# Seven PSUM banks for the dense units, scales loaded first, and a different order of the first pass, in a fused feed-forward, attention and feed-forward kernel

## The chip, the core and the metric

The kernel runs on one core of a Trainium2 chip. Work is done by five engines that each take their own instructions in order and meet only at semaphores: TensorE (PE: matmuls and transposes into PSUM), VectorE (DVE), ScalarE (ACT), GpSimd (POOL) and SyncE (SP, here only the issuer of most DMAs). The metric is the time of one execution in microseconds on the device; lower is better. Three runs of the kernel before gave 1437.31, 1438.16 and 1445.57 us, median 1438.16.

## What is computed

```python
def _layernorm(x, axis=-1, eps=1e-05):
    m = jnp.mean(x, axis=axis, keepdims=True)
    v = jnp.var(x, axis=axis, keepdims=True)
    return (x - m) / jnp.sqrt(v + eps)

x = x + 0.5 * ffn(layernorm(x), w1, s1, w2, s2, w3, s3)
x = x + attention(layernorm(x), wq, wk, wv, wo)          # 32 heads of 16, causal, rotary
x = x + 0.5 * ffn(layernorm(x), w1, s1, w2, s2, w3, s3)

# ffn: W = dequant(w, s); w holds packed int32 bytes, two signed 4-bit values each,
#      s one f32 scale for each group of 64 values
a = x @ W1.T ; b = x @ W3.T ; h = silu(a) * b ; y = h @ W2.T
```

x is 2 x 1024 tokens of 512 channels in f32; the hidden width is 1376; both feed-forward stages share their weights.

## The kernel before

**Tiling.** The 2048 tokens are cut into four chunks of 512. A pass is one stage on one chunk; `PASSES` names 16 of them: first feed-forward (`f1`), query/key/value (`q`), output projection (`o`), second feed-forward (`f2`). Between the `q` passes and the `o` passes lies the attention, with a schedule of its own. Products of f32 are made of three matmuls on high and low halves (`xh`, `xl`; the halves of a weight in `slot`; the halves of h in `gs`).

**Units.** A pass is a list of units, and TensorE's part of a unit fills one PSUM bank of 128 x 512 f32. The units named in the prediction are:
- `unpack w, part`: VectorE takes the two nibbles of packed weights apart (L1084, L1086), ScalarE converts to float (L1273), GpSimd multiplies by the scales (L975), giving `deq`. w is 0, 1, 2 for w1, w3, w2.
- `prep w, ht`: four transposes of `deq` into a bank (L1456; L1463 for w2), read out by ScalarE as high half (L1288) and by VectorE as low half (L1127) of `slot`. ht is a tile of 128 hidden units, 0 to 10. `deq` has two buffers for each of w1 and w3.
- `stat`, `var`, `norm`, `turn`: mean and variance of 128 rows (L1100, L1101, L1106; the power -1/2 on GpSimd, L996, gives `rstd`), normalised rows `xn` (L1116, two buffers), four transposes (L1478) read out as `xh` (ScalarE, L1277) and `xl` (VectorE, L1122). "Turned rows" are these.
- `a ht`, `b ht`: 12 matmuls of 512 columns each (L1433). ScalarE makes `th` of `a` (L1303), VectorE `ub` (L1132) and with `b` the product `gb` (L1141), ScalarE and GpSimd split it into `gs` (L1328, L980).
- `y group, t`: sums of 9 to 12 matmuls (L1503) over a group of ht (0 to 3, 4 to 7, 8 to 10), added to `y` by VectorE (L1151).
- `qk`, `v`, `o`: projections, 12 matmuls each (L1433); `qk` is followed by rotations on VectorE (L1165, L1166, L1172, L1173) and GpSimd (L985, L986, L991).

**Order.** `stream()` writes out one list of all units, `ITEMS`. Every engine walks the same list and does its own part of each unit, so the list is the order of each queue, and an engine that waits holds up all that stands behind. `first_pass_units()` writes the first pass, in which the weights are prepared between the units of chunk 0: `follows` hangs preparations and unpackings on units. `with_turns()` hangs the statistics, norms and turns of the next chunk on the units of this pass, from the unit whose number `TURNS_AFTER` gives (a turn counts as a unit, a preparation does not).

**Banks.** Unit number n uses bank n % 3 (`BANKS` = 3), and `unit()` makes TensorE wait until unit n-3 was read out (`f_free` counts units read out, in order). Banks 3 to 6 of `fb` serve the attention only: `bank_ring()` deals them out, and the first score units that run ahead beside the last dense units use 3 to 6 too. Bank 8 is `po`. In the last sums (`last_sums`) TensorE does most of the first three sums before the last tile of `gs` is ready, and the fourth whole at the end.

**Loads.** SP issues, in program order: packed w1 and w3 tiles 0 and 1, the scales of w1 (40 KB, then 3 KB), those of w3, the rest of packed w1 and w3, packed w2 and its scales, chunk 1 of x, the rotary table. The rows of chunk 0 are loaded by ScalarE's queue at the same time. GpSimd's first product waits for both scale loads of its weight.

## Time and profile before

| | before |
|---|---|
| runs | 1437.31, 1438.16, 1445.57 us |
| profiled execution, its own time and span | 1438.66 us, 1436.9 us |
| TensorE busy | 1393.1 us, 9220 matmuls |
| VectorE, ScalarE, GpSimd busy | 806.3, 513.5, 415.3 us |
| chain that ended last | 86% TensorE, 5% VectorE |
| DMA | 270.66 MB, 188 GB/s mean |

The profile is of one execution. Busy times count compute instructions only. "Idle before" in a row is the time in which the engine stood still just before it, and the name behind the arrow is what ended that. `x12` in a timeline row is the number of instructions merged into it. The granted clock is given as a share of full speed, which is 2.4 GHz; TensorE's lower level is 1.2 GHz.

### The profile page before, as it was taken

To read this page: it belongs to the slowest core of one execution; us is meant where nothing else is said; L and a number is where in the kernel's file an instruction comes from. 1 tells how busy PE (TensorE), PEld (TensorE's weight loads), DVE (VectorE), ACT (ScalarE), POOL (GpSimd) and SP (SyncE) were. 2 spreads that over 40 slices of the span, in tenths; PEclk is the share of its full clock that TensorE was granted. 3 is DMA by queue.
4 is the path that set the end of the run, shared out by engine and by line. 5 is a ranking of instruction groups with operands and counts; after the bars stand their busy time and mean duration, and the time that the engine had idled before them with its cause. 6 is when DMAs were issued, how large, how long until landed. Compare 5 with 4: busy or idle time off the path is not lost.

```text
span 1436.9 us, 23251 instructions
## 1 busy us (share of the span) xinstructions
PE 1393.1 (97%) x9220; PEld 994.1 (69%) x9220; DVE 806.3 (56%) x1424; ACT 513.5 (36%) x749; POOL 415.3 (29%) x490
## 2 busy tenths in 40 slices
PE   5899999999999999999999999999999999999999
PEld 4677878778888877555455455454687888888887
DVE  5764444552533286589898898895442232443222
ACT  3452221111211110477777767777311121111110
POOL 3441112763111271723322322341221131121111
PEclk9999999999999999799999999999999999999999
DMA  7336986777575685834334346322056667645653
GB/s 267 147 147 263 337 319 244 288 275 238 192 255 212 206 293 181 243 93 112 93 74 112 91 104 145 87 66 91 12 213 229 234 241 245 247 180 189 247 197 126
DMA packets 78155, 270.66 MB, mean 188 GB/s; under 512 B 14624, under 2 KB 26592, under 8 KB 56544
## 3 DMA queue, kind: packets, MB, share of 16 engines
q1 hardware_dynamic: 58272, 225.90, 45.7%
q0 software_dynamic: 9984, 25.44, 6.9%
q10 hardware_dynamic: 9792, 17.83, 3.7%
q8 instruction: 75, 1.23, 0.4%
q14 instruction: 32, 0.26, 0.1%
HBM read 204.11 MB, written 64.49 MB: 187 GB/s over the span
## 4 chain that ended last, share of the span: by engine, by line
PE 86%; DVE 5%; ACT 2%; POOL 2%; issue 2%; ACTq 1%; DMA 1%; POOLq 0%; DVEq 0%
PE fb L1433 41%; PE fb L1503 16%; PE po L1635 10%; PE fb L1591 7%; PE fb L1617 6%; PE fb L1556 3%; DVE max_half L1213 2%; PE fb L1478 1%; ACTq L1348 1%; POOL gs L991 1%; DMA slot<-slots_scratch 1%; PE fb L1576 1%; ACT probs L1373 1%; DVE xn L1116 0%; DVE slot L1127 0%
## 5 line engine op out<-in xcount | busy, mean ns | idle before, releaser
L1433 PE MATMUL fb<-xh,slot 128*128 128x512 f32 (+1 forms) x1664 | 530.6, 393 | 10.2 <-DVE xl L1122 3.2
L1433 PEld LDWEIGHTS fb<-xh,slot 128*128 128x128 f32 (+1 forms) x1664 | 309.7, 186 | 83.7 <-DVE ub L1132 4.6
L1433 PE MATMUL fb<-xl,slot 128*128 128x512 f32 (+1 forms) x832 | 324.6, 390 | 0.0
L1373 ACT ACTIVATE probs<-fb 128x1024 f32<-128x1024 f32 (+1 forms) x276 | 253.0, 940 | 103.0 <-PE fb L1556 62.6
L1213 DVE TENSOR_REDUCE max_half<-fb 128x1 f32<-128x512 f32 (+2 forms) x448 | 261.0, 642 | 34.0 <-PE fb L1591 25.0
L980 POOL TENSOR_TENSOR gs<-gb,gs 128x512 fp32r<-128x512 f32 (+1 forms) x88 | 113.5, 1290 | 531.2 <-ACT gs L1328 531.1
L1503 PE MATMUL fb<-slot,gs 128*128 128x512 f32 (+1 forms) x1020 | 243.8, 394 | 3.4 <-DVE slot L1127 3.4
L1503 PEld LDWEIGHTS fb<-slot,gs 128*128 128x128 f32 (+1 forms) x1020 | 188.5, 188 | 49.0 <-issue 4.4
L1303 ACT ACTIVATE th<-fb 128x512 f32<-128x512 f32 (+1 forms) x88 | 52.5, 596 | 422.6 <-PE fb L1433 417.7
L1433 PEld LDWEIGHTS fb<-xl,slot 128*128 128x128 f32 (+1 forms) x832 | 155.1, 186 | 33.0
L1132 DVE SCALAR_TENSOR_TENSOR ub<-th,fb 128x512 f32<-128x512 f32 (+1 forms) x88 | 60.5, 687 | 205.4 <-ACT th L1303 205.4
L1635 PE MATMUL po<-probs,vq 128*17 128x512 f32 (+3 forms) x1536 | 158.8, 501 | 4.2 <-ACT probs L1373 4.0
L1151 DVE SCALAR_TENSOR_TENSOR y<-fb,y 128x512 f32<-128x512 f32 x96 | 66.1, 690 | 127.5 <-PE fb L1503 121.7
L1617 PE MATMUL fb<-qs,ks 50*128 50x512 f32 (+3 forms) x528 | 120.5, 400 | 3.6 <-DVE gb L1173 1.4
L1141 DVE TENSOR_TENSOR gb<-ub,fb 128x512 f32<-128x512 f32 (+1 forms) x88 | 60.4, 687 | 102.7 <-PE fb L1433 102.3
L1556 PE MATMUL fb<-edge,pick 64*128 64x64 bf16 (+1 forms) x1792 | 111.9, 200 | 0.0
L1213 DVE TENSOR_REDUCE rowmax<-fb 128x2 f32<-128x256 f32 (+2 forms) x192 | 103.4, 594 | 12.2 <-PE fb L1556 9.5
L1591 PE MATMUL fb<-ks,qs 48*128 48x512 f32 (+3 forms) x528 | 107.7, 414 | 1.1 <-ACT probs L1373 0.4
L1591 PEld LDWEIGHTS fb<-ks,qs 48*128 48x128 f32 x528 | 52.3, 189 | 74.2 <-issue 67.7
L1617 PEld LDWEIGHTS fb<-qs,ks 50*128 50x128 f32 x528 | 63.1, 192 | 27.1 <-DVE max_half L1213 10.2
L1433 PE MATMUL fb<-slot,xh 128*128 128x512 f32 x256 | 80.2, 394 | 1.3 <-DVE xl L1122 1.1
L1556 PEld LDWEIGHTS fb<-edge,pick 64*128 64x128 bf16 x1792 | 57.2, 96 | 34.3 <-issue 18.8
(92 smaller groups left out, 1256.8 us busy)
## 6 DMA issues: line engine op xcount, KB each, us to landing
slot<-slots_scratch SPq DMA_DIRECT2D x141, 1024.0 KB, 5.7
slots_scratch<-slot SPq DMA_DIRECT2D x17, 1024.0 KB, 3.9
slots_scratch<-stage SPq DMA_DIRECT2D x8, 1024.0 KB, 10.4
o_scratch<-osb POOLq DMA_DIRECT2D x32, 256.0 KB, 3.4
ks<-kh_scratch SPq DMA_DIRECT2D x44, 128.0 KB, 6.1
qs<-qh_scratch POOLq DMA_DIRECT2D x88, 64.0 KB, 2.5
v_scratch<-va SPq DMA_DIRECT2D x16, 272.0 KB, 2.1
vq<-v_scratch POOLq DMA_DIRECT2D x16, 272.0 KB, 7.4
```

What stands on the lines that cost most here:

```text
L980: nc.gpsimd.tensor_tensor(g[0:n, 1, :], gb[k % 2][0:n, :], g[0:n, 0, :].bitcast(F32), ALU.subtract).then_inc(gl_ok, 1)
L1132: nc.vector.scalar_tensor_tensor(out=ub[k % 2][0:r, :], in0=th[k % 2][0:r, :], scalar=1.0, in1=bank(u)[0:r, :], op0=ALU.add, op1=ALU.mult) ...
L1141: nc.vector.tensor_tensor(gb[k % 2][0:r, :], ub[k % 2][0:r, :], bank(u)[0:r, :], ALU.mult).then_inc(f_free, 1)
L1151: nc.vector.scalar_tensor_tensor(out=y[c % 2][:, t, :], in0=bank(u)[:, :], scalar=0.25, in1=y[c % 2][:, t, :], op0=ALU.mult, op1=ALU.add). ...
L1213: nc.vector.tensor_reduce(to, scores, AX.X, ALU.max).then_inc(mx_ok, 1)
L1373: nc.scalar.activation(pr[g % 2][:, 2 * pair:2 * pair + 2, 0:width], banks[:, a:a + 2, 0:width], ACT.Exp, scale=SCALE).then_inc(ex_ok, 1)
L1433: last = nc.tensor.matmul(bank, w, x, start=i == 0, stop=i == len(pairs) - 1)
L1503: last = nc.tensor.matmul(bank(u)[:, :], h, v, start=ht == hts[0] and part == 0, stop=ht == hts[-1] and part == 2)
L1556: return nc.tensor.matmul(cols, pick[i][part][at, :], edge[i][at, :].unsqueeze(1).broadcast_to([ROWS, cols.shape[1], ROWS]), start=False, ...
L1591: last[x] = nc.tensor.matmul(outs[x][:, n, :], qs[q % RINGQ][at, i // HQ, p, i % HQ * P:(i % HQ + 1) * P], ks[q % RINGQ][at, p, half * HAL ...
L1617: last = nc.tensor.matmul(step_bank(g, pair, x)[:, to:to + width], ks[q % RINGQ][at, pair, j * P:(j + 1) * P], qs[q % RINGQ][at, half, pai ...
L1635: last = nc.tensor.matmul(po[32 * h:32 * h + ONES, HALF - width:HALF], vq[q % 2][:, j, h, :], pr[g % 2][:, h, at:at + width], start=j == 0 ...
```

## The change

`dense_banks()` gives each dense unit one of seven banks, in rotation, up to the first unit that may run beside the attention's score units (`BESIDE`); from there to the last `q` unit three banks as before; and seven again from the first `o` unit (`FIRST_AFTER`). TensorE waits for the last user of its bank, whichever it was. Score units that take banks 3 to 6 for the first time wait for their last dense user. The last sums now do most of all four sums ahead. Twenty matmuls of the identity with itself, into bank 6, stand first on TensorE. The scales of w1 and w3 are issued each ahead of its packed tiles; their tails go with the packed rest. In the first pass `prep 1 0` stands before the norms, the four norms before the four turns, `unpack 1 1` behind them; the preparations of w2 come one unit earlier where two stood behind `b`; the statistics, norms and turns of chunk 1 hang on unit 22 and later instead of 8 and later.

```diff
@@ -91,8 +92,8 @@
     out = [("unpack", 0, 0), ("unpack", 0, 1), ("unpack", 1, 0)] + [("stat", 0, t) for t in range(CT)] + [
-        ("var", 0), ("prep", 0, 0), ("unpack", 1, 1)] + [("norm", 0, t) for t in range(CT)] + [
-        ("turn", 0, 0), ("prep", 1, 0), ("turn", 0, 1), ("turn", 0, 2), ("turn", 0, 3), ("unpack", 0, 2), ("unpack", 1, 2)]
+        ("var", 0), ("prep", 0, 0), ("prep", 1, 0)] + [("norm", 0, t) for t in range(CT)] + [
+        ("turn", 0, t) for t in range(CT)] + [("unpack", 1, 1), ("unpack", 0, 2), ("unpack", 1, 2)]
@@ -104,7 +105,7 @@
     for ht in (0, 4):
-        for k, unit in enumerate([("b", ht + 3), ("a", ht + 4), ("b", ht + 4), ("b", ht + 4)]):
+        for k, unit in enumerate([("a", ht + 3), ("b", ht + 3), ("a", ht + 4), ("b", ht + 4)]):
@@ -142,7 +143,7 @@
-TURNS_AFTER = {0: 8, 1: 16, 2: 8, 3: 1, 4: 14, 5: 14, 6: 8, 9: 0, 10: 9, 12: 4, 14: 21}
+TURNS_AFTER = {0: 22, 1: 16, 2: 8, 3: 1, 4: 14, 5: 14, 6: 8, 9: 0, 10: 9, 12: 4, 14: 21}
@@ -458,6 +459,30 @@
+FIRST_AFTER = N["o", PASS["o", 0], 0]
+BESIDE = min(N[ITEMS[i]] for kind, _, items in SCHEDULE if kind == "pre" for i in items if ITEMS[i] in N) - RING + BANKS
+
+
+def dense_banks():
+    of, old, last = [], [], {}
+    at = 0
+    for n in range(len(PE_UNITS)):
+        if n in (BESIDE, FIRST_AFTER):
+            at = 0
+        count = BANKS if BESIDE <= n < FIRST_AFTER else RING
+        of.append(at % count)
+        at += 1
+        old.append(last.get(of[n]))
+        last[of[n]] = n
+    return of, old
+
+
+DENSE_BANK, DENSE_BEFORE = dense_banks()
+DENSE_LAST = {i: max(n for n in range(FIRST_AFTER) if DENSE_BANK[n] == i) for i in range(RING)}
@@ -776,13 +799,12 @@
                 for w in range(2):
+                    load_scales(w, 0, HT - 1, scales_in[w])
                     load_packed(w, 0, 2, first_in[w])
-                for w in range(2):
-                    load_scales(w, 0, HT - 1)
-                    load_scales(w, HT - 1, HT)
                 for w in range(2):
                     load_packed(w, 2, HT - 1, rest_in[w])
                     load_packed(w, HT - 1, HT, rest_in[w])
+                    load_scales(w, HT - 1, HT, rest_in[w])
@@ -970,7 +992,9 @@
-                            pool.wait_ge(scales_in[u[1]], 32 if u[1] < 2 else 16)
+                            pool.wait_ge(scales_in[u[1]], 16)
+                        if u[1] < 2 and u[2] == HT - 1:
+                            pool.wait_ge(rest_in[u[1]], 48)
@@ -1077,7 +1101,7 @@
-                            dve.wait_ge(rest_in[w], 32)
+                            dve.wait_ge(rest_in[w], 48)
@@ -1441,8 +1465,8 @@
-                    if n >= BANKS:
-                        pe.wait_ge(f_free, n - BANKS + 1)
+                    if DENSE_BEFORE[n] is not None:
+                        pe.wait_ge(f_free, DENSE_BEFORE[n] + 1)
@@ -1539,15 +1563,14 @@
-                        for to in range(BANKS):
-                            pe.wait_ge(f_free, N["y", m, group, to] - BANKS + 1)
+                        for to in range(CT):
+                            pe.wait_ge(f_free, DENSE_BEFORE[N["y", m, group, to]] + 1)
...
-                    whole = t >= BANKS
-                    pairs = products(t, hts if whole else hts[-1:])
+                    pairs = products(t, hts[-1:])
...
@@ -1565,6 +1588,8 @@
+                    elif BANK_OF[key][x] >= BANKS:
+                        pe.wait_ge(f_free, DENSE_LAST[BANK_OF[key][x]] + 1)
@@ -1639,6 +1664,8 @@
                 pe.wait_ge(ident_ok, 1)
+                for _ in range(WARM):
+                    nc.tensor.matmul(banks[:, RING - 1, 0:P], ident[:, :], ident[:, :], start=True, stop=True)
```

Line numbers of the kernel after are 22 to 29 higher. On VectorE, from the last statistic of chunk 0 on, the order before is (`slot` is a weight's low half, `xl` a turned row's, `deq` an unpacking):

```order
L1106 TENSOR_SCALAR var<-moments 128x4
L1127 TENSOR_TENSOR slot<-fb,slot 128x512
L1084 TENSOR_SCALAR deq<-packed 128x4x64
L1086 TENSOR_SCALAR deq<-packed 128x4x64
L1116 TENSOR_SCALAR xn<-y,moments,rstd 128x512 x4
L1122 TENSOR_TENSOR xl<-fb,xh 128x4x128
L1127 TENSOR_TENSOR slot<-fb,slot 128x512
L1122 TENSOR_TENSOR xl<-fb,xh 128x4x128 x3
L1084 TENSOR_SCALAR deq<-packed 128x4x64
```

and of the change:

```order
L1130 TENSOR_SCALAR var<-moments 128x4
L1151 TENSOR_TENSOR slot<-fb,slot 128x512 x2
L1140 TENSOR_SCALAR xn<-y,moments,rstd 128x512 x4
L1146 TENSOR_TENSOR xl<-fb,xh 128x4x128 x4
L1108 TENSOR_SCALAR deq<-packed 128x4x64
```

Both low halves now stand ahead of the norms, and the unpacking that stood between them follows the turned rows.

On TensorE, from the end of `b 4` in the first pass to the third sum, the order before is (L1463 a preparation of w2, L1456 one of w1 or w3, L1503 a sum, L1478 a turn of chunk 1):

```order
L1463 MATMUL fb<-ident,deq 128x128 x8
L1503 MATMUL fb<-slot,gs 128x512 x12
L1456 MATMUL fb<-ident,deq 128x128 x4
L1503 MATMUL fb<-slot,gs 128x512 x12
L1478 MATMUL fb<-ident,xn 128x128 x4
L1456 MATMUL fb<-ident,deq 128x128 x4
L1503 MATMUL fb<-slot,gs 128x512 x12
```

and of the change:

```order
L1487 MATMUL fb<-ident,deq 128x128 x4
L1527 MATMUL fb<-slot,gs 128x512 x12
L1480 MATMUL fb<-ident,deq 128x128 x4
L1527 MATMUL fb<-slot,gs 128x512 x12
L1480 MATMUL fb<-ident,deq 128x128 x4
L1527 MATMUL fb<-slot,gs 128x512 x12
```

One preparation instead of two stands between `b 4` and the first sum (the other three stand behind `a 3`, `b 3` and `a 4`), and no turn stands among the sums.

## Rows read from the trace of the kernel before

**Rows 1.** The page: span, and the granted clock in 40 slices

```profile
span 1436.9 us, 23251 instructions
PEclk9999999999999999799999999999999999999999
```

**Rows 2.** Timeline, 0 to 21 us: start, length, engine and line, [idle before <- releaser]

```profile
4.43 0.29 DVE L1084 TENSOR_SCALAR deq<-packed 128x256 int32<-128x256 int32 x1 [1.78 <-DMA packed<-in_w]
...
6.57 0.69 DVE L1100 BATCH_NORM_STATS2 stats<-y 128x6 f32<-128x512 f32 x1
...
8.61 3.04 POOL L975 TENSOR_TENSOR deq<-deq,scales 128x512 f32<-128x512 f32 x3 [7.01 <-DMA scales<-in_s]
...
11.61 1.07 POOL L996 TENSOR_TENSOR rstd<-var,minus_half 128x4 f32<-128x4 f32 x1
...
12.72 1.00 DVE L1116 TENSOR_SCALAR xn<-y,moments,rstd 128x512 f32<-128x512 f32 x2
...
17.38 1.97 PE L1478 MATMUL fb<-ident,xn 128*128 128x128 f32 x8 [1.24 <-DVE xl L1122]
```

**Rows 3.** Waits of TensorE, 26 to 110 us: total us, times, longest

```profile
PE fb L1503 <- DVE slot L1127: 3.4, 2, 1.7
PE fb L1433 <- DVE slot L1127: 1.7, 2, 0.8
PE fb L1456 <- DVE ub L1132: 1.3, 1, 1.3
PE fb L1433 <- DVE xl L1122: 0.9, 1, 0.9
PE fb L1456 <- DVE y L1151: 0.6, 1, 0.6
PE fb L1433 <- DVE ub L1132: 0.5, 1, 0.5
PE fb L1463 <- DVE ub L1132: 0.5, 1, 0.5
```

**Rows 4.** Busy time by stretch: length, then PE, PEld, DVE, ACT, POOL, granted clock

```profile
110.00:272.00 162.00, 160.40 (x757) 129.77 (x756) 78.59 (x130) 37.62 (x72) 38.86 (x31) 1.00 0.79 292
272.00:330.00 58.00, 54.16 (x241) 43.36 (x240) 27.00 (x46) 10.38 (x19) 38.18 (x54) 1.00 0.79 283
330.00:544.00 214.00, 213.14 (x990) 170.78 (x988) 96.51 (x161) 35.11 (x61) 64.86 (x67) 1.00 0.68 231
```

**Rows 5.** DMA: SP's queue 7 to 8 us, one scale load, packed loads, an issue

```profile
q1 hardware_dynamic: 1438, 0.05, 80.9%
...
scales<-in_s SPq DMA_DIRECT2D x1, 40.0 KB, 6.3
...
packed<-in_w SPq DMA_DIRECT2D x2, 256.0 KB, 4.2
...
3.81 3.56 SPq L741 DMA_DIRECT2D scales<-in_s  x1
```

**Rows 6.** The page, costliest groups: the plain f32 product of the attention

```profile
L1635 PE MATMUL po<-probs,vq 128*17 128x512 f32 (+3 forms) x1536 | 158.8, 501 | 4.2 <-ACT probs L1373 4.0
```

**Rows 7.** Chain that ended last, in order of time: the first two units

```profile
20.81 4.47 PE fb L1433 x12
...
26.67 3.02 PE fb L1433 x12
```

**Rows 8.** Timeline of the first pass, VectorE and ScalarE, 43 to 63 us

```profile
43.54 0.69 DVE L1100 BATCH_NORM_STATS2 stats<-y 128x6 f32<-128x512 f32 x1
...
44.36 0.66 DVE L1127 TENSOR_TENSOR slot<-fb,slot 128x512 fp32r<-128x512 f32 x1
...
61.34 1.10 ACT L1288 ACTIVATE slot<-fb 128x512 fp32r<-128x512 f32 x1
...
62.47 1.06 DVE L1127 TENSOR_TENSOR slot<-fb,slot 128x512 fp32r<-128x512 f32 x1 [0.30 <-ACT slot L1288]
```

**Rows 9.** Timeline of TensorE, 270 to 320 us

```profile
273.94 0.73 PE L1433 MATMUL fb<-slot,xh 128*128 128x512 f32 x2 [1.14 <-DVE xl L1122]
...
317.25 0.47 PE L1433 MATMUL fb<-xh,slot 128*128 128x512 f32 x1 [0.82 <-DVE xl L1122]
```

**Rows 10.** Busy time by stretch, columns as in rows 4: start of the attention

```profile
590.00:610.00 20.00, 19.37 (x133) 9.31 (x133) 11.88 (x21) 10.96 (x16) 15.87 (x24) 0.57 0.82 187
```

More of the change, by code:

```diff
@@ L55 @@
 PIECES = 4
+WARM = 20
 W2_ROWS = [(0, 4), (10, 15), (21, 26), (32, 37), (4, 10), (15, 21), (26, 32), (37, 43)]
@@ L598, in build @@
         banks = ctx.enter_context(nc.psum_tensor("fb", [P, RING, CHUNK], F32))
-        fb = [banks[:, i, :] for i in range(BANKS)]
         po = ctx.enter_context(nc.psum_tensor("po", [P, HALF], F32))
@@ L633, in build @@
         sums_in, inverted, inv_out = sem("sums_in"), sem("inverted"), sem("inv_out")
-        FIRST_AFTER = N["o", PASS["o", 0], 0]
         RING_X = LAST_X[PASS["q", 2]]
@@ L639, in bank @@
         def bank(u):
-            return fb[N[u] % BANKS]
+            return banks[:, DENSE_BANK[N[u]], :]
         def score_bank(u, x=0):
@@ L736, in load_packed, with load_scales @@
                                  src.rearrange("(t p r) c -> p t (r c)", p=n, r=4)).then_inc(done, 16)
-                def load_scales(w, lo, hi):
+                def load_scales(w, lo, hi, done):
                     n = hidden_rows(hi - 1)
@@ L741, in load_scales @@
                     sp.dma_start(scales[w][0:n, 4 * lo:4 * hi, :].rearrange("p (t r) s -> p t (r s)", r=4),
-                                 src.rearrange("(t p g) -> p t g", p=n, g=8)).then_inc(scales_in[w], 16)
+                                 src.rearrange("(t p g) -> p t g", p=n, g=8)).then_inc(done, 16)
                 def keys(q):
@@ L1546, in last_sums @@
                         pe.wait_ge(gl_ok, NUMBER["b", m, hts[-1]] + 1)
-                    whole = t >= BANKS
-                    pairs = products(t, hts if whole else hts[-1:])
+                    pairs = products(t, hts[-1:])
                     for i, (w, x) in enumerate(pairs):
-                        last = nc.tensor.matmul(bank(u)[:, :], w, x, start=whole and i == 0, stop=i == len(pairs) - 1)
+                        last = nc.tensor.matmul(bank(u)[:, :], w, x, start=False, stop=i == len(pairs) - 1)
                     last.then_inc(f_ok, 1)
```

## The prediction

> **What bounds the kernel now.** I read the busy times first, then what TensorE waited for, then its idle time stretch by stretch, and last the timeline of the stretches with idle time. TensorE runs at 97% and is the engine that sets the end, so only two things can move the time: its idle time and its clock. The span of 1436.9 us [rows 1] belongs to a run of 1438.66 us, 0.5 us above the median of the three runs, 1438.16.
>
> The idle time lies in few places. Until 9.80 us TensorE does nothing; it waits for GpSimd, which waited 7.01 us for the scales [rows 2]. Rows are then normalised and turned, and the first unit `a` of the first chunk starts at 20.81 us. From there to 110 us the waits sum to 8.9 us [rows 3]. The reader is to see two kinds. A wait on `ub` or `y` is a bank wait: with three banks unit n waits until unit n-3 has been read out. A wait on `slot` or `xl` is for an operand, which no number of banks removes. Later TensorE idles 1.60, 3.84 and 0.86 us in the three stretches from 110 to 544 us [rows 4]. The attention (544 to 1020 us) is not touched, and nothing after it shows a bank wait.
>
> **The start.** Before, the two packed loads land by 4.4 and about 6.1 us, VectorE gets to its statistics at 6.57, GpSimd's three scale products run from 8.61 to 11.65 because the scales come late, `rstd` queues behind them and the first norm starts at 12.72 [rows 2]. Now the order on SP's queue is scales, packed, scales, packed. Between 7 and 8 us SP's queue moved 1438 packets, nearly all of them scales, in 80.9% of 16 engines [rows 5]: 16 x 0.809 / 1438 = 9 ns each. One scale load is 128 x 10 rows, so 1280 packets, 0.7 us alone and about 1.3 us beside the rows of x on ScalarE's queue. So packed 0 lands near 5.6 us, and packed 1, which has two scale loads ahead of it, near 8.2. VectorE works in order: unpack 00, 01, then 10, then four statistics. Unpack 10 now waits until 8.2, statistics end at 8.6 + 4 x 0.83 = 11.9, `rstd` finds GpSimd free and takes 1.07 us, and two `slot` halves stand ahead of the norms: first norm at 13.5, that is 0.8 us *later*. Behind it the chain is shorter. Seven banks and norms ahead of everything leave: norm 0.5, four turns of TensorE at the slow clock (0.86 us apart), the last `xh` 0.6 and `xl` 0.7: 5.7 us, where before it took 20.81 - 12.72 = 8.1 us with waits of 1.24 us inside [rows 2]. `a` starts at about 19.3 us: **-1.5**. The bounds: if packed 1 lands as early as now, 6.1, the gain is 3.5; for the bad side see the third rival. The Trainium skill says under "DMA: Bandwidth & Descriptors", Why small descriptors are slow, that each small packet from HBM pays a fixed overhead, which speaks against putting them first. It gives no time for 32-byte packets; were it to double my 1.3 us for each load, packed 1 would land at 10.8 us, the start would lose 1.1 us instead of gaining 1.5, and the sum below would be -8.75.
>
> **The identity products.** Twenty matmuls of 128 columns start at about 1.6 us, when the identity is ready. No row shows this form. Nearest are the eight transposes, 1.97 us for 8 [rows 2], 0.25 us each, so 5 us in all; the far bound is the plain f32 product `po`, 0.50 us mean at 512 columns [rows 6], so 10 us. They end between 6.6 and 11.6 us, before the turns need TensorE at 14, so they cost nothing; I take 5. What they are to buy is the clock. The first twelve matmuls of `a` take 4.47 us, the next twelve 3.02 [rows 7]: 0.43 against 0.23 us apart for the first eight, that is 1.2 against 2.4 GHz, though the granted clock stands at 1.00 there. TensorE had run 8 transposes just before, idled 1.46 us, and was still slow. Between the products and `a` there will be only 24 transposes with gaps of 2 to 3 us. I take **0** and keep 1.5 us as the bound.
>
> **First chunk, 26 to 64 us.** The 0.5 us wait of `b` on `ub` goes. Then I asked what is late next. `a3` starts at 45.16 because `slot` of its own preparation ends at 45.02; that chain runs through VectorE and ScalarE, and banks do not shorten it. It gets shorter by the 0.54 us saved ahead of it and by the statistic at 43.54 that moves away (0.8 us until `slot` starts at 44.36) [rows 8]. `a4` waits on the same chain with one more statistic on it (the one between stands beside ScalarE's work and frees nothing): `a4` starts 2.15 us earlier. Ahead of the first sums, two preparations stood behind `b4`; the second gave its low half at 63.54, 4.3 us after `b4` ended. Now one stands there: 0.44 us on TensorE, 1.10 ScalarE, 1.06 VectorE [rows 8], 2.7 us with the hops. So the second half of the first sum starts at 59.9 instead of 63.58: **-3.7** in all, out of 5.6 us of waits here. **Turned rows, 64 to 80 us**: the waits on `y` (0.6) and `xl` (0.9) [rows 3] go with the turns: **-1.5**. They reappear at 105 to 125 us, where VectorE is busy about half the time and the next pass needs them 5 us later: 0. **Second group, 108 us**: the same `slot` wait, 4.1 us from `b8` to the second half, becomes 2.7 with one 0.44 us preparation moved ahead: **-1.0**.
>
> **110 to 544 us.** The 1.60 us are three waits on `ub` behind a pair of preparations; all go. At 273.94 a value unit waits 1.14 us for `xl` [rows 9]: a bank wait, goes. At 305.8 and 313.4 (0.93 and 0.51) banks are waited for too, but the next chunk's `a` at 317.25 already waits 0.82 us for its own turned rows, and these hang on GpSimd and ScalarE, so the 1.44 us only move there: nothing. 0.35 at 326 and 0.54 at 453.8 go. Sum **-3.65**. This also says which rows I do not believe: half of the 3.84 us stay.
>
> **The rest.** Scales' tails wait together with the packed rest: needed after 17 us, there by then as before: 0. At the end four half sums instead of three stand ahead; TensorE does the same 36 matmuls and the last one ends where it did; the four stores follow closer, up to three matmuls of 0.23 us closer: 0, bound +0.7.
>
> **Sum.** -1.5 - 3.7 - 1.5 - 1.0 - 3.65 = -11.35. From 1438.66 that is 1427.3, and against the median 0.5 less: 1426.8; I say **1427**.
>
> **Rivals.**
> *1. The clock comes up early or a later drop goes.* If the products leave TensorE at 2.4 GHz and the gaps don't undo it, the turns take 0.45 instead of 0.86 to 1.1 us and `a` is fast: 1.0 + 1.5 = 2.5 us more, 1424.5. For it: after 1.7 us idle at 63.58 TensorE is still fast. Against it: the gaps are longer. The Trainium skill says under "TensorE: Matmul & The Clock Gate", Part 4, that the full clock does not engage for transposes; by that rule the 24 transposes would not bring or hold it, and the slow ones at 17.38 agree. The same case holds for the drop at 590 to 610 us (granted clock 0.57) [rows 10]: those 20 us at half speed cost some 5 us, it begins behind an idle gap, and moving the start by 11 us may shift or remove it: 1422. Together 0.18, 1418 to 1424.5.
> *2. The chain of VectorE and ScalarE gives back less.* VectorE, ScalarE and GpSimd take turns in order from 30 to 52 us; unpackings stand at 1.3 us where GpSimd runs. If the first chunk gains only the stats (1.6) and the start nothing, the sum is 1.6 + 1.5 + 1.0 + 3.65 = 7.7: 1430.5. Chance 0.22, 1429 to 1433.
> *3. The scales hold up the first rows: slower.* A 40 KB scale load took 6.3 us to land, and the issue behind two of them stood for 3.56 us [rows 5]. If SP's queue serves one load after the other at such times, with 4.2 us for a packed load [rows 5], packed 1 lands at 0.8 + 6.3 + 4.2 + 6.3 + 4.2 = 21.8 us instead of 6.1; statistics, norms and `a` all move by 15.7, less the 1.8 us that `rstd` no longer queues for. Start +13.9, with the other terms -9.85: +4, 1442. It decides from a packed 1 landing later than about 17.5 us. Against it: in the slices shown the packets pass at 9 ns, and the load's landing time of 6.3 us contains two packed loads ahead of it. Chance 0.04.
> *4. Nothing changes*, since the stalls only change names: 1436 to 1440. The waits on `ub` from 110 to 272 us alone fill the 1.60 us of that stretch, so this is against the rows: 0.04.
>
> **Numbers.** Forecast 0.52 (1424.5 to 1429), rivals as given. The range from 1419.5 to 1433 leaves out the ends of rivals 1 and 3 and all of 4. A run of this kernel can be told from no change at about 1%, 14.4 us, so at 1423.8 and 1452.5. Faster by over 1%: nearly all of rival 1's clock drop and a little of the forecast's edge, 0.18. Slower by over 1%: 0.01. Within 1%: 0.81.
>
> **What would show it.** Right: `a` of the first chunk starts at 18.5 to 20 us; first norm later than 12.7; waits of 26 to 110 us sum to 2 to 4 us and all are on `slot` or `deq`, none on `ub`; no wait on `ub` up to 544; at the fourth chunk's first `a` (317 less the shift) one wait of about 2.2 us. Wrong: first `a` before 17.5 or after 21, its twelve matmuls in under 3.5 us, waits on DMA between 20 and 60 us, or another length of the slow stretch at the start of the attention, which no step above covers.

## The result: 1427 us, with a trace that gives and takes

| | before | after |
|---|---|---|
| runs made side by side | 1437.31 to 1449.62 us, median 1438.16 (7) | 1422.42 to 1431.5 us, median 1427.04 (7) |
| profiled execution: time, span | 1438.66, 1436.9 us | 1426.98, 1425.2 us |
| TensorE busy, matmul records | 1393.1 us, 9220 | 1395.2 us, 9260 |

The ratio is 0.989 (95% interval 0.987 to 0.991), which is 16 us of 1438 (12.5 to 19); the medians are 11.1 us apart. The forecast was 1427, from a sum of -11.35 us; the two profiled executions differ by 11.68. The stages, however, do not differ as the sum said. The kernel after is read at the same units of TensorE as before (its own times; "gain" is against before):

| unit | before | after | gain | forecast |
|---|---|---|---|---|
| first `a` starts | 20.81 | 20.15 | 0.66 | 1.5 |
| its twelve matmuls end | 25.10 | 22.99 | 2.11 | 1.5 |
| first sum starts | 60.22 | 55.08 | 5.14 | |
| first turn of pass 2 | 186.26 | 175.52 | 10.74 | |
| score row of 48x384 | 543.96 | 527.87 | 16.09 | 11.35 |
| first values (`po`) | 590.72 | 574.62 | 16.10 | 11.35 |
| last values | 1017.62 | 1007.26 | 10.36 | 11.35 |
| last matmul ends | 1433.68 | 1421.96 | 11.72 | 11.35 |

Passes are counted from 0 in `PASSES`; pass 2 is `q` of the first chunk, and its turns are what the expectations below call the turned rows of chunk 2. "Score row of 48x384" is the timeline row of that shape that stands at 543.96 us before (single score units of it stand earlier, beside dense units); the expectations call it the first score unit. "Last values" is the first of the last sixteen matmuls into `po`.

The page of the kernel after, against [rows 1]:

```profile
span 1425.2 us, 23330 instructions
PEclk9999999999999999799999999989999999999999
```

The 7 at the start of the attention is there as before; the 8, which is the slice from 926 to 962 us, is new. The stretches there (length, then busy time of PE, PEld, DVE, ACT, POOL, then the granted clock), after, with the one of [rows 10] shifted:

```profile
575.00:590.00 15.00, 13.27 (x99) 6.49 (x93) 7.90 (x15) 8.69 (x11) 12.55 (x17) 0.61 0.84 206
590.00:610.00 20.00, 20.00 (x217) 9.75 (x215) 15.95 (x31) 13.12 (x18) 7.38 (x15) 0.86 0.45 95
...
940.00:960.00 20.00, 18.75 (x198) 9.19 (x197) 16.07 (x28) 13.40 (x17) 8.25 (x5) 0.85 0.09 28
960.00:980.00 20.00, 19.92 (x188) 9.11 (x186) 16.17 (x30) 13.18 (x17) 0.86 (x2) 0.90 0.40 120
```

and the last two of the kernel before, where the same work stands some 14 us later:

```profile
940.00:960.00 20.00, 19.88 (x215) 10.02 (x215) 17.66 (x34) 15.50 (x21) 10.85 (x11) 1.00 0.46 106
960.00:980.00 20.00, 18.77 (x245) 10.61 (x244) 18.39 (x34) 13.81 (x18) 4.47 (x5) 1.00 0.23 67
```

Both have the same hole of 1.23 us in TensorE there (18.75 and 18.77 of 20 us busy). Behind it the clock fell in one run and not in the other.

**The start** (start, length, engine, line; [idle before <- what ended it]), against [rows 2]:

```profile
6.06 0.29 DVE L1108 TENSOR_SCALAR deq<-packed 128x256 int32<-128x256 int32 x1 [3.40 <-DMA packed<-in_w]
...
8.95 0.60 DVE L1108 TENSOR_SCALAR deq<-packed 128x256 int32<-128x256 int32 x1 [2.00 <-DMA packed<-in_w]
...
13.24 1.03 POOL L1020 TENSOR_TENSOR rstd<-var,minus_half 128x4 f32<-128x4 f32 x1 [1.64 <-DVE var L1130]
14.31 1.00 DVE L1140 TENSOR_SCALAR xn<-y,moments,rstd 128x512 f32<-128x512 f32 x2
...
14.91 3.73 PE L1502 MATMUL fb<-ident,xn 128*128 128x128 f32 x16 [2.23 <-DVE xn L1140]
...
20.15 0.47 PE L1457 MATMUL fb<-xh,slot 128*128 128x512 f32 x1 [1.50 <-DVE xl L1146]
```

Packed 0 and 1 land at 6.06 and 8.95 (5.6 and 8.2 forecast), the first norm comes at 14.31 (13.5), and from it to `a` it takes 5.84 us, as forecast 5.7; before it took 8.09.

**What TensorE waited for**, 20 to 105 us, against [rows 3] (total, times, longest):

```profile
PE fb L1527 <- DVE slot L1151: 1.8, 2, 0.9
PE fb L1457 <- DVE xl L1146: 1.5, 1, 1.5
PE fb L1457 <- DVE slot L1151: 0.9, 1, 0.9
PE fb L1480 <- POOL deq L999: 0.4, 1, 0.4
```

and from 105 to 525 us, all that is left:

```profile
PE fb L1457 <- issue: 2.3, 1, 2.3
PE fb L1502 <- DVE xn L1140: 0.2, 1, 0.2
```

No wait on `ub` or `y` is left, which says that all waits for banks are gone; without the 1.5 us ahead of the first `a` the first list sums to 3.1, against 8.9. The 2.3 us stand ahead of the first `a` of the third chunk, with the two `xl` waits of the kernel before merged into one, as forecast (the forecast called it the fourth chunk; it meant this place, 302.65 us now). The stretches answering [rows 4] show the idle time that is left, 0, 2.6 and 0.3 us:

```profile
100.00:256.00 156.00, 156.00 (x752) 127.96 (x751) 81.17 (x136) 38.66 (x74) 37.03 (x31) 1.00 0.79 297
256.00:314.50 58.50, 55.91 (x256) 45.57 (x255) 26.93 (x47) 10.42 (x19) 40.08 (x55) 1.00 0.82 281
314.50:528.00 213.50, 213.17 (x991) 171.05 (x990) 97.63 (x162) 35.43 (x62) 65.65 (x67) 1.00 0.68 233
```

Idle time in [rows 4] was 6.3 us and is 2.9 now, 3.4 less. Yet from 110 to 544 us of the kernel before, the one after gains 6.7 us. That gap is the main error of the forecast, and one pair of places shows it. Before, two places with a pair of preparations ahead of an `a` (TensorE, 156 to 162 us):

```profile
156.59 1.03 PE L1471 MATMUL fb<-ident,packed 128*128 128x128 f32 x8
157.62 0.47 PE L1433 MATMUL fb<-xh,slot 128*128 128x512 f32 x1
...
160.45 1.03 PE L1471 MATMUL fb<-ident,packed 128*128 128x128 f32 x8
162.01 0.50 PE L1433 MATMUL fb<-xh,slot 128*128 128x512 f32 x1 [0.53 <-DVE ub L1132]
```

and the same two after:

```profile
147.25 1.03 PE L1495 MATMUL fb<-ident,packed 128*128 128x128 f32 x8
148.04 0.47 PE L1457 MATMUL fb<-xh,slot 128*128 128x512 f32 x1
...
150.89 1.03 PE L1495 MATMUL fb<-ident,packed 128*128 128x128 f32 x8
151.68 0.48 PE L1457 MATMUL fb<-xh,slot 128*128 128x512 f32 x1
```

From start to start it is 0.79 us where no bank is waited for. Before, it is 1.03 us at the first place, with no wait listed, and 1.56 at the second, with 0.53 listed. The row of eight transposes is 1.03 us long, and the next matmul can start after 0.79: I call the last 0.24 us of a row its drain. Idle time is counted from the end of the drain. So a wait for a bank costs 0.24 us more than the idle time in the list, and one under 0.24 us shows nothing at all, as here before (0.95 us from start to start) and after (0.79):

```profile
175.93 1.03 PE L1471 MATMUL fb<-ident,packed 128*128 128x128 f32 x8
176.88 1.43 PE L1503 MATMUL fb<-slot,gs 128*128 128x512 f32 x5
```

```profile
165.54 1.03 PE L1495 MATMUL fb<-ident,packed 128*128 128x128 f32 x8
166.33 0.94 PE L1527 MATMUL fb<-slot,gs 128*128 128x512 f32 x3
```

The two traces settle the size. Between 110 and 544 us (100 and 528 after) a matmul of 512 columns follows a transpose 29 times. After, all 29 start 0.03 us behind it. Before, fifteen do; eight start 0.15 to 0.27 us behind with no idle time listed, and six wait with 3.59 us listed. Together they start 6.4 us closer now, 2.8 us of it in no list. The unit at 273.94 gives 1.3, and the waits on `xl` ahead of the third chunk's `a` and at 326 us cost 1.0 more than they did: 6.7 in all.

### The profile page after: what moved, and what is told of

It reads as the page before. It is cut to its first block, busy times and chain, and to the rows that moved or that the text cites. A ratio compares the mean times of both kernels' runs of the same rounds, so it can differ in the third digit from the quotient of the medians.

```text
span 1425.2 us, 23330 instructions
## 1 busy us (share of the span) xinstructions
PE 1395.2 (98%) x9260; PEld 999.1 (70%) x9260; DVE 806.6 (57%) x1424; ACT 514.1 (36%) x749; POOL 415.5 (29%) x490
## 3 DMA queue, kind: packets, MB, share of 16 engines
q8 instruction: 75, 1.23, 0.4%
## 4 chain that ended last, share of the span: by engine, by line
PE 89%; DVE 5%; DMA 2%; ACT 1%; issue 1%; POOL 1%; ACTq 0%; SPq 0%; DVEq 0%; POOLq 0%
PE fb L1457 43%; PE fb L1527 16%; PE po L1660 10%; PE fb L1616 7%; PE fb L1642 7%; PE fb L1579 3%; DVE max_half L1237 2%; PE fb L1502 1%; DMA slot<-slots_scratch 1%; PE fb L1601 1%; ACT probs L1397 1%; PE fb L1495 0%; PE fb L1480 0%; DMA packed<-in_w 0%; DMA qs<-ml 0%
## 5 line engine op out<-in xcount | busy, mean ns | idle before, releaser
L1327 ACT ACTIVATE th<-fb 128x512 f32<-128x512 f32 (+1 forms) x88 | 52.5, 596 | 414.4 <-PE fb L1457 408.6
```

## Experiments

Each ran on the chip beside the kernel before. "48x384" is the score row of the table above, the last fixed point ahead of the attention's uneven part. Most have one run and one profile; their times say little, and the fixed points of their profiles are compared.

**1. Without the identity products.**

```
-WARM = 20
+WARM = 0
```

> The changed kernel without the twenty identity products. In the changed kernel the first `a` starts at 20.15 us and its twelve matmuls take 2.84 us up to the next unit (4.29 before the change). Theory P: the products brought the full clock; without them the twelve take 4.3 us and everything behind is 1.4 us later (first score unit of the attention at 529.3 instead of 527.87 us). Theory T: the four turns, now without a gap, brought it; without the products the twelve still take 2.8 to 2.9 us and the first score unit stays within 0.3 us of 527.9. Under both the first `a` starts at 20.0 to 20.4 us; the first preparation at 8.46 us has slow transposes (0.21 us each instead of 0.11).

One run: 1434.14 us. `a`'s twelve matmuls took 4.73 us, 48x384 came at 530.18, 2.3 us later than with products. That looked like the products' work. Run 8 takes it back.

**2. The seven banks alone.**

```
-WARM = 20
+WARM = 0
 (order of the first pass, preparations, loads and TURNS_AFTER as before)
```

> The kernel before with the seven banks and nothing else of the change (old order, old loads, no products). Theory D (a bank wait costs more than its idle row shows, since the drain of the last matmul, 0.24 us, counts as busy): up to the first score unit (543.96 us before) it gains 0.5 at the first `a`, about 1 in the first pass and 6.5 to 7 behind it, so that unit starts at 535 to 537. Theory L (the idle rows tell the whole): it gains 3.65 behind the first pass and about 1.5 in it, so 538.5 to 539.5. The time: 1429.5 to 1431 under D, 1433 under L, both give or take 4 for the granted clock in the attention.

1430.59 us median (1428.08 to 1438.13), ratio 0.990 (0.986 to 0.994). 48x384 at 537.08: 6.9 us gained, 0.1 short of what I expected from the hidden drain and more than the listed waits give. The 6.9 are a low estimate, since the clock fell three times in this profile where it stayed full in the one before:

```profile
44.00:48.00 4.00, 4.00 (x12) 3.04 (x11) 3.97 (x8) 2.22 (x4) 3.44 (x3) 0.57 0.64 262
```

The same (0.58 and 0.57) stands from 105 to 109 and from 310 to 314 us. Each takes up to 1.7 us (4 us at 0.57), so the banks alone are worth between 6.9 and 12.0. From the turns of pass 2 to those of pass 3 it takes 73.88 us against 76.04, and 73.84 with the whole change: this part is the banks' alone, and no drop lies in it. The first `a` starts at 19.86 us, 0.95 earlier than before and 0.29 earlier than with the whole change.

**3. All but the seven banks.**

```
-        count = BANKS if BESIDE <= n < FIRST_AFTER else RING
+        count = BANKS
```

> The changed kernel with three banks for the dense units throughout (and the old last sums), all else of the change kept. Theory D: 0.24 us and more for each bank wait, so 7 to 9 us later at the first score unit than the changed kernel (527.87), at 535 to 537; theory L: 4 to 5 us later, 532 to 533. Both: the first `a` still starts at 20.0 to 20.6 us, since the order of norms and turns and not the banks shortened that chain, unless turn 3 waits for a bank. The time lies 4 to 9 us above the changed kernel's.

1444.17 us median (1437.69 to 1448.98), ratio 1.001 (0.999 to 1.004). Both theories missed: I expected 48x384 at 532 to 537, and it comes at 548.20, 4.2 us *later* than before. Single waits on `ub` and `xl` grow to 2.6 and 2.7 us, and behind these two the clock fell (0.51 from 51 to 54.5 us, 0.57 from 276 to 280), which takes up to 3.4 of the 4.2. So the other edits gain nothing without the banks. The banks gain 6.9 without them, and both together 16.1; the parts do not add up, since with three banks the new order makes waits of its own.

**4. Turned rows of the second chunk at their old place.**

```
-TURNS_AFTER = {0: 22,
+TURNS_AFTER = {0: 8,
```

> The changed kernel with the statistics, norms and turns of the second chunk where they were (from unit 8 on). My sum gave the move 1.6 us in the first chunk and part of 1.5 us among the sums. If that is right, the first score unit starts 2 to 3.5 us later than in the changed kernel (527.87), at 530 to 531.4, and waits on `slot` come back between 40 and 60 us. Rival: with seven banks TensorE's lead covers the statistics, and it starts less than 1 us later.

One run: 1431.86 us. The first sum comes 1.8 us later than in the changed kernel and the turns of pass 2 2.9; at 48x384 it is 4.6, of which 1.5 belong to a granted clock of 0.83 in one stretch of 10 us behind the hole ahead of the third chunk's `a`. The 2.9 us hold a drop too:

```profile
43.00:46.50 3.50, 3.50 (x10) 2.69 (x9) 3.47 (x7) 1.86 (x4) 3.30 (x3) 0.52 0.65 269
```

The wait on `slot` is 1.65 us (0.86 in the changed kernel), and the clock that fell behind it takes up to 1.7. The move alone is therefore worth between 1.2 and 2.9 us. I had forecast 1.5 for it and 1.6 of the first chunk's gain for the statistics, 3.1 together.

**5. The loads in the old order.**

```
-                    load_scales(w, 0, HT - 1, scales_in[w])
                     load_packed(w, 0, 2, first_in[w])
+                for w in range(2):
+                    load_scales(w, 0, HT - 1, scales_in[w])
+                    load_scales(w, HT - 1, HT, scales_in[w])
```

> The changed kernel with the loads in the old order (packed 0, packed 1, then the scales); banks, products and the order of the first pass stay new. Theory 'the loads are worth nothing here': packed 1 lands near 6 instead of 8.95 us, GpSimd's first product comes near 8.6 instead of 6 to 7, the first norm stands between 13.3 and 14.3 as now (14.31), the first unit a starts at 19.5 to 20.5 (20.15 with the new order), turned rows of chunk 2 at 175 to 176 (175.52); time 1424 to 1431. Rival 'the loads give the start': a at 20.8 or later and everything behind it 0.7 us or more later. On the clock: if the identity products decide a's speed, its twelve matmuls take 2.8 to 3.0 us here too; if it is chance, either 2.9 or 4.2 to 4.7.

One run: 1425.31 us. `a` at 20.20 (20.15), the turns of pass 2 at 175.56 (175.52). With the new order of norms and turns, the order of the loads is worth nothing; what the scales gain, the packed tiles lose.

**6. The kernel before, with the identity products.**

```
                 pe.wait_ge(ident_ok, 1)
+                for _ in range(20):
+                    nc.tensor.matmul(banks[:, RING - 1, 0:P], ident[:, :], ident[:, :], start=True, stop=True)
```

> The kernel before with the twenty identity products alone. Theory 'products are needed but the short chain of turns behind them too': TensorE stands still 1.24 us among the turns here, so a stays slow: 4.2 to 4.7 us for its twelve matmuls (4.29 before), start of a at 20.8, milestones up to the attention within 0.7 us of before; time 1435 to 1442. Rival 'products suffice': a in 2.8 to 3.0 us, everything behind it 1.3 to 2.1 us earlier; 1434 to 1437.

One run: 1446.62 us, `a` in 4.90 us. From first to last values it took 433.68 us with the clock at 0.87, 0.50 and 0.60 from 960 to 990, where the kernel before took 426.90. `a` starts as before, but the turns of pass 2 come 1.2 us later and the time is above the 1435 to 1442 that I expected. So the late drop of the clock belongs to neither kernel: it can come in the old one too.

**7. Holes of TensorE around the attention filled.** `pad` adds products with a row of zeros.

```
+                def pad(k):
+                    for _ in range(k):
+                        nc.tensor.matmul(po[0:1, 0:P], table_in[:, 0:1], ident[:, :], start=False, stop=False)
 first scores:      + 6 identity products into po
 behind values(0):  + pad(8)
 ahead of the hole of 1.23 us in the last third:  + pad(6)
 last third, ahead of the values that are not the first of a step:  + pad(4)
```

> The changed kernel with small extra matmuls where TensorE has holes around the attention: six identity products before the first scores, eight one-column products that add zero (a row of zeros as weights) behind the first values, six ahead of the hole of 1.23 us in the last third, four ahead of four value steps. Theory 'a hole brings the drop of the granted clock': the slow stretch at the start of the attention (590 to 610 before, 580 to 595 after) goes or shrinks to under 2 us lost, and so do the drops at 940 to 1010 us; from first to last values 424 to 428 us instead of 432.64 (before 426.90); time 1417 to 1423. Rival 'the drop comes with the load of the stage and not with a hole': the stretch of 0.5 to 0.6 stays with some 5 us lost, first to last values 430 to 434; time 1426 to 1430, the fillers' own 1 to 2 us more than the changed kernel.

1421.59 us median (1419.25 to 1424.49), ratio to before 0.987 (0.983 to 0.990). The stretches answering the ones above:

```profile
560.00:580.00 20.00, 19.52 (x155) 14.20 (x153) 10.51 (x19) 7.30 (x11) 14.86 (x12) 1.00 0.95 304
580.00:600.00 20.00, 18.68 (x196) 9.06 (x192) 16.83 (x33) 13.63 (x18) 13.48 (x22) 1.00 0.92 175
...
940.00:960.00 20.00, 20.00 (x254) 11.16 (x256) 18.12 (x33) 13.00 (x18) 5.82 (x4) 1.00 0.25 68
960.00:980.00 20.00, 18.70 (x211) 8.47 (x199) 13.09 (x24) 15.36 (x21) 0.93 (x2) 1.00 0.27 83
```

Full clock everywhere in the attention; first to last values take 424.80 us instead of 432.64. The fillers themselves, on TensorE:

```profile
571.30 1.50 PE L1691 MATMUL po<-ident 128*128 128x128 f32 x12
...
576.77 1.91 PE L1656 MATMUL po<-ident,table_in 128*1 128x128 f32 x16
```

They lie where the changed kernel has holes of 1.38 and 1.73 us. The hole that I left open shows the other side in the same run:

```profile
302.37 0.68 PE L1457 MATMUL fb<-xh,slot 128*128 128x512 f32 x1 [2.16 <-issue]
302.85 0.63 PE L1457 MATMUL fb<-xl,slot 128*128 128x512 f32 x1
```

Matmuls 0.43 us apart instead of 0.23: the clock fell here, and not in the changed kernel's run, where the same hole had 2.30 us.

**8. Without the identity products, again** (the edit of 1).

> The changed kernel without the twenty identity products, a second time. Theory 'the products bring a's speed': a's twelve matmuls take 4.2 to 4.8 us again (4.73 the first time, 2.84 with products), the turned rows of chunk 2 come at 177 to 178 us (177.48 the first time, 175.52 with products); up to the attention 2.0 to 2.4 us later than the changed kernel. Rival 'a's clock is drawn by chance from run to run': a in 2.8 to 3.0 us in this run, and chunk 2 at 175.5 to 176.

One run: 1425.1 us, and `a` took 2.83 us:

```profile
8.47 1.09 PE L1480 MATMUL fb<-ident,deq 128*128 128x128 f32 x4 [8.47 <-POOL deq L999]
11.57 1.12 PE L1480 MATMUL fb<-ident,deq 128*128 128x128 f32 x4 [2.02 <-POOL deq L999]
14.82 3.73 PE L1502 MATMUL fb<-ident,xn 128*128 128x128 f32 x16 [2.13 <-DVE xn L1140]
20.05 0.47 PE L1457 MATMUL fb<-xh,slot 128*128 128x512 f32 x1 [1.50 <-DVE xl L1146]
20.36 0.40 PE L1457 MATMUL fb<-xl,slot 128*128 128x512 f32 x1
20.60 0.62 PE L1457 MATMUL fb<-xh,slot 128*128 128x512 f32 x2
```

The turns of pass 2 came at 175.36, 0.16 ahead of the changed kernel. `a`'s clock is drawn from run to run; the products are not needed for it. In the changed kernel they do bring the full clock, but it is gone again before `a`:

```profile
5.00:11.80 6.80, 3.75 (x32) 3.33 (x31) 3.67 (x11) 2.26 (x4) 3.08 (x3) 1.00 1.13 320
11.80:18.60 6.80, 4.57 (x20) 3.49 (x19) 5.63 (x14) 2.39 (x4) 1.03 (x1) 0.50 1.06 367
```

**9. The preparations of w2 at their old places.**

```
-        for k, unit in enumerate([("a", ht + 3), ("b", ht + 3), ("a", ht + 4), ("b", ht + 4)]):
+        for k, unit in enumerate([("b", ht + 3), ("a", ht + 4), ("b", ht + 4), ("b", ht + 4)]):
```

> The changed kernel with the preparations of w2 in their old places (two behind b of tile 4 and of tile 8, so that two stand ahead of the first sums); all else new. Theory 'each is a wait for a slot': the first sums' second half comes about 1.5 us later than 57.61 and the second group's 1.0 us later, 2.5 us together at the turned rows of chunk 2 (178.0 instead of 175.52) and up to the attention (score row of 48x384 at 530.4 instead of 527.87); waits on slot ahead of sums 2 x 1.7 to 2 us instead of 2 x 0.9. Rival 'with seven banks the place of a preparation matters no more': within 0.5 us of the changed kernel at all these points. Time 1424 to 1433, which cannot tell them apart.

One run: 1427.12 us. The waits of TensorE on `slot` ahead of sums, 20 to 110 us (1.8, 2, 0.9 in the changed kernel):

```profile
PE fb L1527 <- DVE slot L1151: 3.7, 2, 1.9
```

`a` was slow in this run (5.26 us), so its first twelve matmuls end 2.58 us later than in the changed kernel. Counted from there, the second halves of the two first sums come 1.86 and 2.84 us later, so 1.86 for the first place and 0.98 for the second (1.5 and 1.0 expected); it stays 2.8 up to 510 us.

**10. The start of the first pass in its old order.**

```
-        ("var", 0), ("prep", 0, 0), ("prep", 1, 0)] + [("norm", 0, t) for t in range(CT)] + [
-        ("turn", 0, t) for t in range(CT)] + [("unpack", 1, 1), ("unpack", 0, 2), ("unpack", 1, 2)]
+        ("var", 0), ("prep", 0, 0), ("unpack", 1, 1)] + [("norm", 0, t) for t in range(CT)] + [
+        ("turn", 0, 0), ("prep", 1, 0), ("turn", 0, 1), ("turn", 0, 2), ("turn", 0, 3), ("unpack", 0, 2), ("unpack", 1, 2)]
```

> The changed kernel with the first pass's start in the old order (unpack 1 1 ahead of the norms, turn 0, prep 1 0, turns 1 to 3), identity products, loads and banks as in the changed one. Theory 'a's clock comes from the turns standing close together': TensorE stands still 1.2 us among the turns again, a starts at 20.5 to 21.0 and its twelve matmuls take 4.1 to 4.8 us, as in all four kernels so far whose turns were apart (4.15 to 4.90), where five of six with the turns in one row took 2.8 to 2.9; score row of 48x384 at 530 to 531. Rival 'drawn by chance or brought by the products': a in 2.8 to 3.0 us, score row at 528.3 to 529.

One run: 1423.35 us.

```profile
15.15 1.11 PE L1502 MATMUL fb<-ident,xn 128*128 128x128 f32 x4 [5.79 <-DVE xn L1140]
...
21.69 0.47 PE L1457 MATMUL fb<-xh,slot 128*128 128x512 f32 x1 [1.96 <-DVE xl L1146]
```

`a` starts 1.54 us later, and everything up to the turns of pass 2 stays 1.4 to 1.5 later: that is what the new order is worth beside the new loads. Against run 2, which has both old orders and no products (19.86), `a` is 1.83 us later here. Ahead of `a` the two differ in the loads and the products alone, so the new order of the first pass only makes up for what these cost. But `a` took 2.82 us, behind a hole of 1.96 us and turns that stood apart. So its speed does not hang on the turns standing close either. That theory fell.

**11. More filled** (7, and eight identity products ahead of an `a`, meant for the hole at 302 us).

```
+                        if u[1] == 5:
+                            pe.wait_ge(f_free, DENSE_BEFORE[n] + 1)
+                            for _ in range(8):
+                                nc.tensor.matmul(bank(u)[:, 0:P], ident[:, :], ident[:, :], start=True, stop=True)
```

> The kernel with fillers around the attention, and eight identity products more in the hole of 2.2 to 2.3 us ahead of the fourth chunk's first a (302 us). Theory 'holes bring the drops': no stretch under full granted clock between 30 and 1400 us, first to last values 424.5 to 426 us, time 1417 to 1422, 4 to 7 us less than the changed kernel run beside it; the fillers lie inside the hole and cost at most 0.3 us. Rival 'the profiled run of the filled kernel was lucky, or the drops come elsewhere instead': 2 us or less between this and the changed kernel, drops in the attention's records as before.

1421.33 us median (1420.54 to 1424.42), ratio 0.985 (0.982 to 0.987). I had the wrong pass: pass 5 is the fourth chunk, and there is no hole ahead of its `a`.

```profile
387.83 1.95 PE L1470 MATMUL fb<-ident 128*128 128x128 f32 x16
389.53 0.48 PE L1457 MATMUL fb<-xh,slot 128*128 128x512 f32 x1
```

The stretch that holds them takes 69.43 us against 67.65: 1.8 us lost, their whole length. A filler costs nothing only inside a hole. The hole at 304.00 us (2.23 us) stayed open, and this time no drop followed it. In the attention the clock was full again (425.37 us from first to last values).

**12. The changed kernel again**, on the same chip as 11.

> The changed kernel itself beside the filled one. If drops behind holes are what the changed kernel loses in the attention: 1424 to 1429 us, first to last values 430 to 433 us (432.64 in its first profile; 430.4 to 433.8 in four of its variants), one or two stretches at 0.5 to 0.9 between 570 and 600 and between 940 and 1010 us. On a's speed: 2.8 to 2.9 us for its twelve matmuls at chance 5 in 6, 4.7 else. Rival 'the losses are chance': any of these gone without an edit.

1428.03 us median (1421.11 to 1434.92), ratio 0.988 (0.984 to 0.991). In its profiled run `a` was slow (4.30 us, with products; I had given that one chance in six) and first to last values took 434.45 us, above the 430 to 433 that I expected:

```profile
20.11 0.76 PE L1457 MATMUL fb<-xh,slot 128*128 128x512 f32 x1 [1.50 <-DVE xl L1146]
20.68 0.63 PE L1457 MATMUL fb<-xl,slot 128*128 128x512 f32 x1
```

Set beside 11, the medians are 6.7 us apart, the intervals of the ratios just overlap. The spread differs too: 4 us over five runs with fillers (5 over six in run 7), 14 us over six without (9 over seven in the first comparison). The record also has the granted clock of each timed run as a whole, and there the two kernels meet only at one end: 0.994 to 0.998 in the eleven runs with fillers, 0.980 to 0.994 in the thirteen of the changed kernel. The kernel before had 0.984 to 0.996 in the 35 runs beside the experiments.

**What is fixed and what is drawn.** With fourteen profiles, the time between two fixed units separates into two kinds. Some stretches repeat within 0.1 us in all kernels that share the edit; others jump.

| stretch | three banks (before; 3; 6) | seven banks, new order (after; 1; 8; 12) |
|---|---|---|
| turns of pass 2 to those of pass 3 | 76.04; 76.06; 76.00 | 73.84; 73.86; 73.86; 73.85 |
| `a`'s twelve matmuls | 4.29; 4.15; 4.90 | 2.84; 4.73; 2.83; 4.30 |
| first to last values | 426.90; 423.94; 433.68 | 432.64; 434.73; 430.41; 434.45 |

`a` was fast (2.8 us) in 5 of 10 profiles with identity products and in 1 of 4 without. From first to last values all fourteen lie between 423.9 and 434.7 us. Three banks gave 423.9 to 433.7, seven without fillers 427.0 to 434.7. The twelve without fillers all have a drop at the start of the attention, worth 1.6 to 7 us (from the first values to the fifth transpose of `rowmax` behind them it takes 63.4 us before, 64.8 after, 59.0 and 59.7 with fillers), and eight of the twelve a second one behind the 1.23 us hole, worth 3 to 8 us (one of three with three banks, seven of nine with seven). Ten of the twelve have a third, short one behind a hole of 1.7 us just ahead of the last values. The two with fillers have none of the three. For the first, twelve of twelve against none of two is hard to call chance; for the second the two profiles alone would not do, and the granted clocks of the eleven timed runs speak for it.

## Why the prediction came out right, step by step

That the median is the forecast 1427 is luck. The total was right, but its parts were not: a term too small by 3, an end term too small by 1.4, and two draws of the clock that went opposite ways.

- **Start, -1.5: came to -0.66.** The mechanism was right: the norm came later, and the chain behind it was 2.2 us shorter. The failed part is the landing: packed 1 at 8.95 instead of 8.2, its unpacking 0.60 instead of 0.29 us beside GpSimd, and so the statistics ended at 12.96 instead of 11.9. The terms of that chain sum to 5.2 us and not to the 5.7 that I wrote; 5.84 were measured. Runs 5 and 10 give loads 0 and order -1.5, but only with the rest of the change around them: the banks alone bring `a` to 19.86 in the one profile of run 2, a gain of 0.95. So the banks explain what the start gained, and no profile shows a gain from the edits made for it.
- **Products, 0: right, though this run looks as if it were wrong.** `a` took 2.84 us, under the 3.5 that I had set as the mark of an error, 1.45 us of gain. Without run 8 I would have booked it for the products. The gain is a draw. The Trainium skill says under "TensorE: Matmul & The Clock Gate", Part 4, that the full clock does not engage for transposes. Run 8 disagrees: nothing but 24 transposes ran ahead of `a`, and its first matmuls stood 0.31 and 0.24 us apart (0.56 and 0.43 in the kernel before).
- **First chunk -3.7, second group -1.0: right**, -3.86 and -1.0. Run 9 gives 1.86 and 0.98 for the preparations alone.
- **Turned rows -1.5: came to -2.4.** The two waits that went each had a hidden drain of 0.24 us; the rest is not split further. Run 4 gives 1.2 to 2.9 us for the move as a whole, the statistics included.
- **110 to 544 us, -3.65: came to -6.7.** This is the step that failed, by its size. I summed idle time ("all go", "only move there: nothing"). Every bank wait there costs 0.24 us more than its row lists, and those between 0 and 0.24 us were not in any view. What shows it are starts of equal pairs, 0.79, 1.03 and 1.56 us, and the places counted above, which give the 6.7. Run 2 measured the banks alone at 6.9 us or more up to 544.
- **Attention, "not touched": lost 5.7 us.** True of the work, not of the clock: 1.4 us were lost in the first drop and 4.1 in the second. The profile before had a cheap draw at 940 to 1000 us, the one after a dear one; run 6 drew a dear one with the old kernel, run 10 a cheap one with the new (427.00). Rival 1 had the right mechanism (a drop behind a hole that an edit elsewhere shifts or removes), but only as a gain.
- **The end, 0: came to -1.36.** The last projections and sums have hidden drains too: behind ten rows of transposes there, the next matmul starts 1.1 us closer in sum than before, where 0.07 us of idle time was listed. Three-bank kernels take 415.8 to 416.8 us from last values to the end of the last matmul, the seven-bank ones 414.4 to 415.7 but for run 1, with a clock drop there. The stores behind the last matmul took 3.3 us in both, as forecast.

Sum: -0.66 - 1.45 - 3.86 - 2.4 - 1.0 - 6.7 + 5.7 - 1.4 = -11.8. Without the two draws the edit gives about 16 us. The ratio of the first comparison gives 16 too (12.5 to 19 us), though its runs hold draws as well; the medians are 11.1 us apart there and 17.1 in the comparison of run 12.

Rival 2 (the chain gives back less) is excluded by the 3.86 us of the first chunk, of which run 9 gives 1.86 to the preparations. Rival 3 (scales hold up the rows) had its point at a landing of 17.5 us; it was 8.95. Rival 4 fell with the first list of waits.

What stays open: what decides between a drop and none behind the same hole. I did not find it in the traces. Open too is whether the change itself makes drops in the attention more likely: where both kernels ran on one chip, the mean granted clock was 0.989 before (11 runs) and 0.987 after (6), too close for their spread. That holes are needed was tested by filling them in two profiles and eleven timed runs; that fillers pay in every place was not, and their gain in time is at the edge of the spread.

## What to carry to other kernels

Where TensorE waits for a PSUM bank, compare the starts of equal pieces of work with and without the wait, and do not sum listed idle time: the row's drain hides part of each wait. A gain at a fixed point also holds every drop of the clock ahead of it, as in runs 2, 3 and 4, so look for these first. Before giving a cause to a difference of a few microseconds between two profiles, cut both at the same instructions and look which stretches repeat and which are drawn anew each time. Holes of one or two microseconds in TensorE cost more than themselves when the clock falls behind them; here work that was not needed could fill them, but only exactly there, since outside a hole it cost its full length.

## What I had not expected of the hardware

- The granted clock fell behind holes of 1.2 to 2.7 us in some runs and not in others: ahead of the third chunk's `a` it fell behind 2.00, 2.19 and 2.16 us in runs 2, 4 and 7, and stayed full in the eight other profiles with seven banks, whose holes there were 1.87 to 2.50 us long. The length of the hole does not decide it.
- A plain f32 identity product of 128 columns is recorded as two passes (x40 for twenty), 0.21 us each at first and 0.11 us later; twenty took 6.3 us instead of my 5.
- Matmuls that add zero from a single row seem to keep the clock like full products: the eight of run 7 took 1.91 us and had no drop behind them (six full products stood 5 us ahead of them), and the late holes, filled with such matmuls alone, had none either in runs 7 and 11.
